# Graph layer and dense masked attention on one core: query columns in thirteen chunks (12 x 484 + 464) in place of fourteen of 448

## The chip, the core and the metric

One NeuronCore of a Trainium2 chip runs the whole kernel. The metric is the time of one execution on the device in microseconds; the median of three runs is compared. The profile is of a further execution.

## What is computed

Two layers on a graph of 6250 nodes with 96 features and 206250 edges. The first normalizes the node features, sums `h[src] + edge_attr` over the edges of each destination and sends the sum through a two-layer perceptron. The second is attention over the same edges, with four heads of 24 features:

```python
scores = jnp.clip(jnp.einsum('ehd,ehd->eh', q, k), -10.0, 10.0)
exp_s = jnp.exp(scores)
norms = jax.ops.segment_sum(exp_s, rows, num_segments=nvar)[rows]
w = exp_s / (norms + 1e-08)
res = jax.ops.segment_sum(w[:, :, None] * v, rows, num_segments=nvar).reshape(nvar, d)
return embeds + res
```

Here `rows` are the edges' sources and `cols` their destinations; the residual `x` is added to what is returned.

## The kernel before, in words

`prelude` and `graph` (the first 1139 us) prepare the nodes, sum the edges, and leave in DRAM a matrix `count_d` with 6272 x 6272 entries: how many edges lead from one node to another. They leave the keys `kb` and values `vb` in SBUF, and the queries `q_d` and the residual rows `xh_d` in DRAM. The change does not touch them.

`attention` then computes the second layer densely, with the counts as weights: 6272 key nodes are 49 tiles (`NT`) of 128, one node per partition, and 6272 query nodes lie along the columns, in 14 chunks (`NC_`) of 448 (`CW`). A chunk goes through all 49 tiles. For one tile the engines do this:

- PE, `scores` (L1184): four matmuls, one per head, keys of the tile against the chunk's queries. Heads 0 and 1 go to `sca`, heads 2 and 3 to one of two halves of `scb`, so `sca` has one buffer and `scb` two. It waits for the clip of the tile before (`clip_a`), which empties `sca`. A matmul stands as two instructions in the trace.
- VectorE: relu of head 3 in place (L1313), the clip of heads 0 and 1 from `sca` to the ring `wa` (L1318), and the weights of heads 2 and 3, a maximum and the product with the counts, from `scb` to the ring `wb` (L1287). These three follow one another in every tile; the relu waits for all four scores, the weights for ACT's exponential.
- ACT: relu of head 2 (L1242), the exponential of heads 2 and 3 (L1246), for which it waits on both relus, and the exponential of heads 0 and 1 in `wa` (L1250), behind the clip.
- POOL: the product of `wa` with the counts (L1270).
- PE, `weigh` (L1197): four matmuls of the values with the weights of the tile three before (`LAG`), added up in `acc` over the 49 tiles. Column 24 of the values is one, so the sum of weights, the denominator, comes with it.
- SP: loads the counts of a tile (128 rows of 448 columns of `count_d`, L1154) into one of seven buffers (`C`), seven tiles ahead, as the products release them. At tile 21 of a chunk it stores the chunk before (L1166), waits for that, and loads the chunk's residual rows (L1159).

At the start of a chunk, the chunk before is finished: VectorE copies `acc` to `accs` at tile 3 (`take`, L1295), PE transposes it behind the scores of tile 5 (`turn`, L1205), VectorE divides behind tile 7 (`divide`, L1300 to L1306: denominator, reciprocal, product), POOL adds the residual behind tile 10 (`add`, L1262). In this form the chunk is four tiles of 112 (`CT`) nodes on the partitions. The last chunk does the same with nothing to run beside it, and its store (L1170, L1172: three tiles of 112 rows and one of 90, as 6250 nodes end there) closes the kernel.

The order is written out by hand in `all_chunks`, the same for each engine: chunk 0, a loop of six passes over a body of two chunks (they use the two halves of `qb`, `acc` and `scb` alternately), and chunk 13 as straight code:

```python
chunk(0, 0, False)
with eng.Fori(0, NC_ // 2 - 1) as i:
    chunk(2 * i + 1, 1, True)
    chunk(2 * i + 2, 0, True)
chunk(NC_ - 1, 1, True)
end(NC_ - 1, 1)
```

Of the kernel before, what the change touches and what calls it, by code (L numbers as in the profile page):

```python
# [1085 lines left out]
def attention(nc, count_d, xh_d, kb, q_d, vb, ident, out):  # L1086
# [11 lines left out]
    with ctx:  # L1098
# [31 lines left out]
        def all_chunks(eng, chunk, end):  # L1130

            chunk(0, 0, False)
            with eng.Fori(0, NC_ // 2 - 1) as i:
                chunk(2 * i + 1, 1, True)
                chunk(2 * i + 2, 0, True)
            chunk(NC_ - 1, 1, True)
            end(NC_ - 1, 1)

        @block.sync
        def _(sp):  # L1140
            def chunk(c, par, after):
                cols = bass.ds(c * CW if isinstance(c, int) else sp.snap(c * CW), CW)
# [18 lines left out]

            def store(c, last):
# [2 lines left out]
                if last == CT:
# [8 lines left out]
            all_chunks(sp, chunk, lambda c, par: store(c, N - c * CW - 3 * CT))  # L1174

        @block.tensor
        def _(pe):
# [12 lines left out]
            def weigh(c, par, t):  # L1190
                n = c * NT + t
                pe.wait_ge(w_b, n + 1)
                pe.wait_ge(w_a, n + 1)
                for pair, w in ((1, wb), (0, wa)):
                    for h in range(2):
                        q = 2 * pair + h
                        last = pe.matmul(acc[32 * q:32 * q + 32, par, 0:CW], vb[:, t, q, :],  # L1197
                                         w[:, ring(t), h, :], start=(t == 0), stop=(t == NT - 1))
                last.then_inc(pv_done, 1)

            def turn(c, par):

                pe.wait_ge(acc_out, c + 1)
                for i in range(4):
                    last = pe.transpose(acc[0:CT, par, i * P:(i + 1) * P], accs[:, i * CT:(i + 1) * CT],  # L1205
                                        ident[:, :])
                last.then_inc(tq_ready, 1)

            def chunk(c, par, after):
                pe.wait_ge(q_in, 16 * (c + 1))  # L1210
                for t in range(NT):
                    n = c * NT + t


# [4 lines left out]
                    scores(t, par)
                    if t >= LAG:  # L1220
                        if t == LAG and after:

                            pe.wait_ge(den_s, 3 * c)
                        weigh(c, par, t - LAG)
                    elif after:
                        weigh(c - 1, 1 - par, NT - LAG + t)
                    if t == LAG + 2 and after:
                        turn(c - 1, 1 - par)

            def end(c, par):  # L1230
                for t in range(NT - LAG, NT):
                    weigh(c, par, t)
                turn(c, par)
            all_chunks(pe, chunk, end)

        @block.scalar
        def _(act):
            def chunk(c, par, after):
                for t in range(NT):
                    n, r = c * NT + t, ring(t)  # L1240
                    act.wait_ge(sc_b, n + 1)
                    act.activation(scb[:, (par + t) % 2, 0, 0:CW], scb[:, (par + t) % 2, 0, 0:CW],  # L1242
# [3 lines left out]
                    act.activation(scb[:, (par + t) % 2, :, 0:CW], scb[:, (par + t) % 2, :, 0:CW],  # L1246
# [3 lines left out]
                    act.activation(wa[:, r, :, :], wa[:, r, :, :], ACT.Exp).then_inc(exp_a, 1)  # L1250
            all_chunks(act, chunk, lambda c, par: None)

        @block.gpsimd
        def _(pool):
# [3 lines left out]
            def add(c):  # L1258

                pool.wait_ge(den_s, 3 * c + 6)  # L1260
                pool.wait_ge(xh_in, 16 * (c + 1))  # L1261
                pool.tensor_tensor(res[:, :, :, :], res[:, :, :, :],  # L1262
                                   xh[:, :, :].rearrange("p t (h d) -> p t h d", h=HEADS), ALU.add).then_inc(o_ready, 1)

            def chunk(c, par, after):
                for t in range(NT):
# [3 lines left out]
                    pool.tensor_tensor(wa[:, r, :, :], wa[:, r, :, :],  # L1270
                                       cnt[:, t % C, :].unsqueeze(1).to_broadcast([P, 2, CW]),
                                       ALU.mult).then_inc(w_a, 1)
                    if t == LAG + 7 and after:
# [4 lines left out]
        def _(dve):
# [3 lines left out]
            def weights(c, par, t):  # L1282
# [4 lines left out]
                dve.scalar_tensor_tensor(out=wb[:, ring(t), :, :], in0=scb[:, (par + t) % 2, :, 0:CW], scalar=REST_LO,  # L1287
                                         in1=cnt[:, t % C, :].unsqueeze(1).to_broadcast([P, 2, CW]),
                                         op0=ALU.max, op1=ALU.mult).then_inc(w_b, 1)

            def take(c, par):
# [3 lines left out]
                dve.tensor_copy(accs[:, :], acc[:, par, 0:CW]).then_inc(acc_out, 1)  # L1295

            def divide(c, par):
                dve.wait_ge(tq_ready, c + 2)
                num = acc[0:CT, par, :].rearrange("p (t h d) -> p t h d", t=4, h=HEADS)
                dve.tensor_tensor(den[:, :, :, :], num[:, :, :, DH:DH + 1], tiny[:, :, :, :], ALU.add).then_inc(den_s, 1)  # L1300
                dve.wait_ge(den_s, 3 * c + 4)
                dve.reciprocal(den[:, :, :, :], den[:, :, :, :]).then_inc(den_s, 1)
# [3 lines left out]
                dve.tensor_tensor(res[:, :, :, :], num[:, :, :, 0:DH],  # L1306
                                  den[:, :, :, :].to_broadcast([CT, 4, HEADS, DH]), ALU.mult).then_inc(den_s, 1)

            def chunk(c, par, after):
                for t in range(NT):  # L1310
                    n, r = c * NT + t, ring(t)
                    dve.wait_ge(sc_b, n + 1)
                    dve.tensor_scalar(scb[:, (par + t) % 2, 1, 0:CW], scb[:, (par + t) % 2, 1, 0:CW], 0.0, None,  # L1313
# [8 lines left out]
                    if after and t == LAG + 4:
                        divide(c - 1, 1 - par)

            def end(c, par):
                take(c, par)
                divide(c, par)
# [23 lines left out]
```

## Time and profile before

| what | value |
|---|---|
| median of three runs | 3112.59 us (3110.37 to 3120.61) |
| the profiled execution | 3118.88 us |
| its span, first to last instruction | 3117.0 us |
| mean granted clock of PE | 0.980 |
| attention's part of the span | from the first L1313 at 1138.8 us to the end, 1978 us |
| one plain chunk of 49 tiles | 138.88 us |

The attention stage is two thirds of the span and a repetition of one pattern, the tile: 686 times 2.80 us. Its rows are therefore read at three scales: windows of whole chunks, groups of instructions by line for the mean of each form, and the timeline of a single tile for the order and the waits. Numbers of the page that cover the whole span mix the stages.

### The profile page before, as it was taken

What the parts mean: (1) busy time and instruction counts of PE and PEld (TensorE: products, weight loads), DVE (VectorE), ACT (ScalarE), POOL (GpSimd) and SP (SyncE); (2) the same over time, 40 slices, a digit from 0 to 9 for tenths busy, and PEclk for the clock granted to TensorE, in tenths of its full rate; (3) what the DMA queues carried; (4) which work ended last, traced back from release to release, by engine and by line L of the source; (5) the groups of instructions that cost most, each with busy time, mean ns of one, the idle gap of its engine ahead of it and who ended that gap; (6) DMA issues with size and microseconds to landing.
All of it is one profiled execution on the core that took longest, in us unless ns stands there. A gap on an engine that the chain in (4) does not pass through costs nothing. (4 is left out here: it accounts for less than half of the span.)

```text
span 3117.0 us, 75553 instructions
## 1 busy us (share of the span) xinstructions
PE 2256.7 (72%) x23929; PEld 1082.0 (35%) x23929; DVE 2657.8 (85%) x3792; ACT 2354.2 (76%) x3739; POOL 1603.4 (51%) x991
## 2 busy tenths in 40 slices
PE   4388888888888866667666666666666666666666
PEld 3277777777777731111111111111111111111111
DVE  5776777777777759999999999999999999999998
ACT  0376777777777758888878888887888888888887
POOL 1411111111111127777767777777777777777776
PEclk9799999999999979999999999999999999999999
DMA  5587777877777733233323333233332333233232
GB/s 157 143 283 259 267 271 270 275 268 269 269 268 268 271 129 83 83 88 88 85 82 87 85 84 86 84 88 86 87 85 84 85 85 86 82 88 88 86 85 59
DMA packets 325587, 450.06 MB, mean 144 GB/s; under 512 B 119217, under 2 KB 286969, under 8 KB 325331
## 3 DMA queue, kind: packets, MB, share of 16 engines
q1 hardware_dynamic: 265628, 282.06, 31.6%
q10 hardware_dynamic: 58903, 163.27, 14.2%
q8 instruction: 122, 2.00, 0.3%
q0 software_dynamic: 800, 1.64, 0.2%
q14 instruction: 134, 1.10, 0.1%
HBM read 268.78 MB, written 178.07 MB: 143 GB/s over the span
## 5 line engine op out<-in xcount | busy, mean ns | idle before, releaser
L1270 POOL TENSOR_TENSOR wa<-wa,counts 128x896 f32<-128x896 f32 x686 | 1429.2, 2083 | 532.9 <-ACT wa L1250 532.9
L1184 PE MATMUL sca<-qb,kb 32*128 32x448 f32 x2744 | 712.5, 595 | 629.5 <-DVE wa L1318 610.5
L1287 DVE SCALAR_TENSOR_TENSOR wb<-scb,counts 128x896 f32<-128x896 f32 x686 | 749.1, 1092 | 71.3 <-issue 6.8
L1246 ACT ACTIVATE scb<-scb 128x896 f32<-128x896 f32 x686 | 618.8, 902 | 162.7 <-DVE scb L1313 162.7
L1318 DVE TENSOR_SCALAR wa<-sca 128x896 f32<-128x896 f32 x686 | 740.9, 1080 | 0.0
L1184 PE MATMUL scb<-qb,kb 32*128 32x448 f32 x2744 | 712.5, 595 | 0.0
L1250 ACT ACTIVATE wa<-wa 128x896 f32<-128x896 f32 x686 | 652.8, 952 | 17.9
L1197 PE MATMUL acc<-wb,vb 128*32 128x448 f32 x2744 | 656.8, 557 | 2.5 <-POOL wa L1270 2.5
L1197 PE MATMUL acc<-wa,vb 128*32 128x448 f32 x2744 | 656.9, 557 | 0.0
L1184 PEld LDWEIGHTS sca<-qb,kb 32*128 32x128 f32 x2744 | 208.4, 185 | 1180.7 <-DVE wa L1318 1145.2
L930 ACT ACTIVATE slab<-grp 128x392 f16<-128x392 f32 x784 | 380.2, 498 | 233.5 <-PE grp L1034 167.9
L1005 PE MATMUL acc<-hpart,slab 128*128 128x288 f16 x2401 | 501.6, 288 | 48.4 <-ACT rowsT L917 48.1
L1242 ACT ACTIVATE scb<-scb 128x448 f32<-128x448 f32 x686 | 362.2, 528 | 161.9 <-PE scb L1184 161.7
L1313 DVE TENSOR_SCALAR scb<-scb 128x448 f32<-128x448 f32 x686 | 433.8, 632 | 28.7 <-PE scb L1184 28.2
L1008 PE MATMUL tp<-ident,slab 128*128 128x128 f16 x2401 | 456.0, 220 | 0.0
L917 ACT ACTIVATE rowsT<-tp 128x512 f32<-128x512 f32 (+1 forms) x637 | 367.0, 576 | 33.6 <-ACT rowsT L917 29.1
L763 DVE TENSOR_TENSOR code_oh<-iota_g,codes 128x784 f16<-128x784 f16 x392 | 221.4, 565 | 143.7 <-PE grp L1034 133.1
L635 POOL TENSOR_TENSOR rel<-dst_w,base 128x20 f32<-128x20 f32 x98 | 26.5, 290 | 608.7 <-DMA dst_w<-dstf_d 608.7
L1034 PE MATMUL grp<-code_oh,lane_oh 128*128 128x98 f16 x3136 | 277.3, 211 | 60.8 <-ACT slab L930 41.5
L1005 PEld LDWEIGHTS acc<-hpart,slab 128*128 128x128 f16 x2401 | 234.3, 98 | 126.2 <-ACT rowsT L917 78.6
L766 DVE TENSOR_TENSOR lane_oh<-place_g,lanes 128x1024 f16<-128x1024 f16 x392 | 277.4, 708 | 0.0
L1197 PEld LDWEIGHTS acc<-wb,vb 128*32 128x32 f32 x2744 | 99.4, 108 | 456.8 <-issue 439.6
(158 smaller groups left out, 1951.9 us busy)
## 6 DMA issues: line engine op xcount, KB each, us to landing
counts<-count_d SPq DMA_DIRECT2D x686, 224.0 KB, 2.5
count_d<-rowsT ACTq DMA_DIRECT2D x294, 512.0 KB, 3.5
attr_w<-in_edge_attr SPq DMA_DIRECT2D x392, 240.0 KB, 3.9
keys_d<-srct SPq DMA_DIRECT2D x1, 6875.0 KB
dst_w<-dstf_d SPq DMA_DIRECT2D x196, 5.0 KB, 4.3
count_d<-rowsT ACTq DMA_DIRECT2D x49, 64.0 KB, 3.3
q_d<-qt SPq DMA_DIRECT2D x49, 64.0 KB, 3.3
qb<-q_d SPq DMA_DIRECT2D x14, 224.0 KB, 2.6
```

Source lines behind the costliest of these rows:

```text
L917: act.activation(rowsT[:, buf, half:half + len(tiles) * P], tp[:, (par + batch) % 2, 0:len(tiles) * P], ACT.Copy).then_inc(tp_used, 1)
L930: act.activation(slab[:, par, :, hg * HG * DW:(hg + 1) * HG * DW].rearrange("p t (w d) -> p t w d", d=DW), grp[:, hg % 2, 0:HG * CODE].rea ...
L1005: pe.matmul(acc[:, par, 0:3 * D], slab[:, par, t, :], hpart[:, t, :, :].rearrange("p a f -> p (a f)"), start=(t == 0), stop=(t == NT - 1), ...
L1008: last = pe.matmul(tp[:, (par + batch) % 2, j * P:(j + 1) * P], slab[:, par, t, :], ident16[:, :], start=True, stop=True)
L1184: last = pe.matmul(bank, kb[32 * q:32 * q + 32, t * P:(t + 1) * P], qb[32 * q:32 * q + 32, par, :], start=True, stop=True)
L1197: last = pe.matmul(acc[32 * q:32 * q + 32, par, 0:CW], vb[:, t, q, :], w[:, ring(t), h, :], start=(t == 0), stop=(t == NT - 1))
L1246: act.activation(scb[:, (par + t) % 2, :, 0:CW], scb[:, (par + t) % 2, :, 0:CW], ACT.Exp, scale=-1.0).then_inc(exp_b, 1)
L1250: act.activation(wa[:, r, :, :], wa[:, r, :, :], ACT.Exp).then_inc(exp_a, 1)
L1270: pool.tensor_tensor(wa[:, r, :, :], wa[:, r, :, :], cnt[:, t % C, :].unsqueeze(1).to_broadcast([P, 2, CW]), ALU.mult).then_inc(w_a, 1)
L1287: dve.scalar_tensor_tensor(out=wb[:, ring(t), :, :], in0=scb[:, (par + t) % 2, :, 0:CW], scalar=REST_LO, in1=cnt[:, t % C, :].unsqueeze(1) ...
L1313: dve.tensor_scalar(scb[:, (par + t) % 2, 1, 0:CW], scb[:, (par + t) % 2, 1, 0:CW], 0.0, None, ALU.max).then_inc(relu_1, 1)
L1318: dve.tensor_scalar(wa[:, r, :, :], sca[:, :, 0:CW], CLIP, -CLIP, ALU.min, ALU.max).then_inc(clip_a, 1)
```

## The change

`CW` becomes 484, `NC_` 13; twelve chunks have 484 columns and the last (`LASTW`) 464. Every access that spanned a chunk's whole buffer gets the width `wd` of its chunk, and every access by its transposed form the width `ct = wd // 4`: 121, and 116 in the last chunk. The loop has five passes; chunk 0, chunk 11 and chunk 12 are straight code. The last store becomes three tiles of 116 rows and one of 94. Buffers that are `CW` wide grow with it.

```diff
-CW = 448
-NC_ = NP // CW
+CW = 484
+NC_ = -(-NP // CW)
 CT = CW // 4
+LASTW = NP - (NC_ - 1) * CW
...
-            chunk(0, 0, False)
-            with eng.Fori(0, NC_ // 2 - 1) as i:
-                chunk(2 * i + 1, 1, True)
-                chunk(2 * i + 2, 0, True)
-            chunk(NC_ - 1, 1, True)
-            end(NC_ - 1, 1)
+            assert NC_ % 2 == 1 and LASTW % 4 == 0
+            chunk(0, 0, False, CW)
+            with eng.Fori(0, (NC_ - 3) // 2) as i:
+                chunk(2 * i + 1, 1, True, CW)
+                chunk(2 * i + 2, 0, True, CW)
+            chunk(NC_ - 2, 1, True, CW)
+            chunk(NC_ - 1, 0, True, LASTW)
+            end(NC_ - 1, 0, LASTW)
...
-                    sp.dma_start(cnt[:, t % C, :], rows[t * P:(t + 1) * P, cols]).then_inc(t_in[t % C], 16)
+                    sp.dma_start(cnt[:, t % C, 0:wd], rows[t * P:(t + 1) * P, cols]).then_inc(t_in[t % C], 16)
                     if t == 3 * C:
                         if after:
-                            store(c - 1, CT)
-
-                        sp.dma_start(xh[:, :, :], xh_d[cols, :].rearrange("(t p) f -> p t f", p=CT)
+                            store(c - 1, CT, CT)
+
+                        sp.dma_start(xh[0:wd // 4, :, :], xh_d[cols, :].rearrange("(t p) f -> p t f", p=wd // 4)
                                      ).then_inc(xh_in, 16)
...
-                    sp.dma_start(out[c * CW:c * CW + 3 * CT, :].rearrange("(t p) f -> p t f", p=CT),
-                                 res3[:, 0:3, :]).then_inc(o_out, 16)
-                    sp.dma_start(out[c * CW + 3 * CT:N, :], res3[0:last, 3, :]).then_inc(o_out, 16)
+                    sp.dma_start(out[c * CW:c * CW + 3 * ct, :].rearrange("(t p) f -> p t f", p=ct),
+                                 res3[0:ct, 0:3, :]).then_inc(o_out, 16)
+                    sp.dma_start(out[c * CW + 3 * ct:N, :], res3[0:last, 3, :]).then_inc(o_out, 16)
...
-                                     qb[32 * q:32 * q + 32, par, :], start=True, stop=True)
+                                     qb[32 * q:32 * q + 32, par, 0:wd], start=True, stop=True)
...
-                                       cnt[:, t % C, :].unsqueeze(1).to_broadcast([P, 2, CW]),
+                                       cnt[:, t % C, 0:wd].unsqueeze(1).to_broadcast([P, 2, wd]),
...
-                dve.tensor_copy(accs[:, :], acc[:, par, 0:CW]).then_inc(acc_out, 1)
+                dve.tensor_copy(accs[:, 0:wd], acc[:, par, 0:wd]).then_inc(acc_out, 1)
...
-                    dve.tensor_scalar(wa[:, r, :, :], sca[:, :, 0:CW], CLIP, -CLIP, ALU.min, ALU.max).then_inc(clip_a, 1)
-                    weights(c, par, t)
+                    dve.tensor_scalar(wa[:, r, :, 0:wd], sca[:, :, 0:wd], CLIP, -CLIP, ALU.min, ALU.max).then_inc(clip_a, 1)
+                    weights(c, par, t, wd)
...
```

## Rows read from the trace of the kernel before

**Rows 1.** Windows of chunks 9, 10, 12: us, busy (count) per engine, PEclk, DMA.

```profile
2408.79:2547.67 138.88, 94.02 (x784) 23.43 (x788) 133.95 (x152) 116.19 (x147) 101.12 (x50) 1.00 0.30 85
...
2547.67:2688.89 141.22, 95.31 (x796) 23.43 (x788) 133.78 (x152) 117.07 (x148) 104.84 (x51) 1.00 0.31 87
...
2827.77:2967.07 139.30, 94.81 (x792) 23.45 (x788) 133.77 (x151) 116.61 (x147) 102.96 (x51) 1.00 0.30 86
```

**Rows 2.** Groups by line, 1150 to 3117 us: count, busy, mean ns, idle before.

```profile
L1270 POOL TENSOR_TENSOR wa<-wa,counts 128x896 f32<-128x896 f32 x684 | 1425.0, 2083 | 523.8 <-ACT wa L1250 523.8
...
L1287 DVE SCALAR_TENSOR_TENSOR wb<-scb,counts 128x896 f32<-128x896 f32 x683 | 745.8, 1092 | 69.7 <-issue 5.4
...
L1318 DVE TENSOR_SCALAR wa<-sca 128x896 f32<-128x896 f32 x683 | 737.6, 1080 | 0.0
...
L1313 DVE TENSOR_SCALAR scb<-scb 128x448 f32<-128x448 f32 x683 | 431.9, 632 | 20.6 <-PE scb L1184 20.1
```

**Rows 3.** Timeline, one tile at full clock: start us, us, engine, line.

```profile
2002.40 0.63 DVE L1313 TENSOR_SCALAR scb<-scb 128x448 f32<-128x448 f32 x1
...
2002.94 1.08 DVE L1318 TENSOR_SCALAR wa<-sca 128x896 f32<-128x896 f32 x1
...
2003.13 0.90 ACT L1246 ACTIVATE scb<-scb 128x896 f32<-128x896 f32 x1 [0.20 <-DVE scb L1313]
...
2004.08 0.65 PE L1184 MATMUL sca<-qb,kb 32*128 32x448 f32 x2 [0.88 <-DVE wa L1318]
...
2004.12 1.09 DVE L1287 SCALAR_TENSOR_TENSOR wb<-scb,counts 128x896 f32<-128x896 f32 x1
...
2004.57 0.54 PE L1184 MATMUL scb<-qb,kb 32*128 32x448 f32 x2
...
2005.21 0.53 ACT L1242 ACTIVATE scb<-scb 128x448 f32<-128x448 f32 x1 [0.20 <-PE scb L1184]
...
2005.21 0.63 DVE L1313 TENSOR_SCALAR scb<-scb 128x448 f32<-128x448 f32 x1
```

**Rows 4.** Chain that ended last, 30 tiles apart: start us, us, what.

```profile
3014.70 0.90 ACT scb L1246
...
3098.83 0.90 ACT scb L1246
```

**Rows 5.** Timeline, VectorE at a chunk's tiles 3 and 4.

```profile
1996.27 0.61 DVE L1295 COPY accs<-acc 128x448 f32<-128x448 f32 x1
...
1996.80 0.62 DVE L1313 TENSOR_SCALAR scb<-scb 128x448 f32<-128x448 f32 x1
```

**Rows 6.** Groups by line, 1150 to 3117 us: short and narrow forms.

```profile
L1197 PE MATMUL acc<-wb,vb 128*32 128x448 f32 x2744 | 656.8, 557 | 2.5 <-POOL wa L1270 2.5
...
L1262 POOL TENSOR_TENSOR res<-res,xh 112x384 f32<-112x384 f32 x14 | 14.1, 1006 | 4.6 <-DVE res L1306 4.6
...
L1205 PE MATMUL acc<-ident,accs 128*112 128x128 f32 x56 | 9.5, 295 | 0.7 <-DVE accs L1295 0.7
...
L1295 DVE COPY accs<-acc 128x448 f32<-128x448 f32 x14 | 8.6, 616 | 3.6 <-PE acc L1197 3.6
...
L1300 DVE TENSOR_TENSOR den<-acc,tiny 112x16 f32<-112x16 f32 x14 | 2.3, 165 | 1.2 <-PE acc L1205 1.2
```

**Rows 7.** Windows, as rows 1: one tile's stretch at half clock.

```profile
2128.24:2131.60 3.36, 3.36 (x16) 0.71 (x16) 2.49 (x3) 2.12 (x3) 2.08 (x1) 0.50 0.07 23
```

**Rows 8.** Timeline: VectorE's relu at the end of that stretch.

```profile
2130.20 0.63 DVE L1313 TENSOR_SCALAR scb<-scb 128x448 f32<-128x448 f32 x1 [0.84 <-PE scb L1184]
```

**Rows 9.** The page, part 6, the counts loads: KB, median us to landing.

```profile
counts<-count_d SPq DMA_DIRECT2D x686, 224.0 KB, 2.5
```

**Rows 10.** DMA queues, 3113.5 to 3116.5 and 0 to 13 us: packets, MB, share.

```profile
q1 hardware_dynamic: 457, 0.16, 22.1%
...
q10 hardware_dynamic: 121, 0.83, 26.5%
```

**Rows 11.** Waits, 1160 to 3100 us: total us, times, longest us.

```profile
DVE scb L1313 <- PE scb L1184: 18.6, 18, 2.2
```

More of the change, by code:

```diff
@@ L1130, in all_chunks, with chunk @@
         def all_chunks(eng, chunk, end):
-            chunk(0, 0, False)
-            with eng.Fori(0, NC_ // 2 - 1) as i:
-                chunk(2 * i + 1, 1, True)
-                chunk(2 * i + 2, 0, True)
-            chunk(NC_ - 1, 1, True)
-            end(NC_ - 1, 1)
+            assert NC_ % 2 == 1 and LASTW % 4 == 0
[6 more added lines that the diff above has]
+            end(NC_ - 1, 0, LASTW)
         @block.sync
         def _(sp):
-            def chunk(c, par, after):
-                cols = bass.ds(c * CW if isinstance(c, int) else sp.snap(c * CW), CW)
+            def chunk(c, par, after, wd):
+                cols = bass.ds(c * CW if isinstance(c, int) else sp.snap(c * CW), wd)
                 if after:
@@ L1153, in chunk, with store @@
                         sp.wait_ge(w_b, n - C + 1)
[L1154 removed]
+                    sp.dma_start(cnt[:, t % C, 0:wd], rows[t * P:(t + 1) * P, cols]).then_inc(t_in[t % C], 16)
                     if t == 3 * C:
                         if after:
[L1157 to L1159 removed]
+                            store(c - 1, CT, CT)
+                        sp.dma_start(xh[0:wd // 4, :, :], xh_d[cols, :].rearrange("(t p) f -> p t f", p=wd // 4)
                                      ).then_inc(xh_in, 16)
[L1162 removed]
+            def store(c, ct, last):
                 sp.wait_ge(o_ready, c + 1)
                 res3 = res[:, :, :, :].rearrange("p t h d -> p t (h d)")
[L1165 removed]
+                if last == ct:
                     sp.dma_start(out[bass.ds(c * CW, CW), :].rearrange("(t p) f -> p t f", p=CT),
@@ L1169, in store @@
                 else:
-                    sp.dma_start(out[c * CW:c * CW + 3 * CT, :].rearrange("(t p) f -> p t f", p=CT),
-                                 res3[:, 0:3, :]).then_inc(o_out, 16)
-                    sp.dma_start(out[c * CW + 3 * CT:N, :], res3[0:last, 3, :]).then_inc(o_out, 16)
+                    sp.dma_start(out[c * CW:c * CW + 3 * ct, :].rearrange("(t p) f -> p t f", p=ct),
+                                 res3[0:ct, 0:3, :]).then_inc(o_out, 16)
+                    sp.dma_start(out[c * CW + 3 * ct:N, :], res3[0:last, 3, :]).then_inc(o_out, 16)
                     sp.wait_ge(o_out, 16 * (c + 2))
-            all_chunks(sp, chunk, lambda c, par: store(c, N - c * CW - 3 * CT))
+            all_chunks(sp, chunk, lambda c, par, wd: store(c, wd // 4, N - c * CW - 3 * (wd // 4)))
         @block.tensor
@@ L1196, in weigh, with turn, chunk @@
                         q = 2 * pair + h
-                        last = pe.matmul(acc[32 * q:32 * q + 32, par, 0:CW], vb[:, t, q, :],
-                                         w[:, ring(t), h, :], start=(t == 0), stop=(t == NT - 1))
+                        last = pe.matmul(acc[32 * q:32 * q + 32, par, 0:wd], vb[:, t, q, :],
+                                         w[:, ring(t), h, 0:wd], start=(t == 0), stop=(t == NT - 1))
                 last.then_inc(pv_done, 1)
-            def turn(c, par):
+            def turn(c, par, ct):
                 pe.wait_ge(acc_out, c + 1)
                 for i in range(4):
-                    last = pe.transpose(acc[0:CT, par, i * P:(i + 1) * P], accs[:, i * CT:(i + 1) * CT],
+                    last = pe.transpose(acc[0:ct, par, i * P:(i + 1) * P], accs[:, i * ct:(i + 1) * ct],
                                         ident[:, :])
                 last.then_inc(tq_ready, 1)
-            def chunk(c, par, after):
+            def chunk(c, par, after, wd):
                 pe.wait_ge(q_in, 16 * (c + 1))
@@ L1218, in chunk @@
                         pe.wait_ge(w_b, n - 1)
-                    scores(t, par)
+                    scores(t, par, wd)
                     if t >= LAG:
@@ L1223, in chunk, with end @@
                             pe.wait_ge(den_s, 3 * c)
-                        weigh(c, par, t - LAG)
+                        weigh(c, par, t - LAG, wd)
                     elif after:
-                        weigh(c - 1, 1 - par, NT - LAG + t)
+                        weigh(c - 1, 1 - par, NT - LAG + t, CW)
                     if t == LAG + 2 and after:
-                        turn(c - 1, 1 - par)
-            def end(c, par):
+                        turn(c - 1, 1 - par, CT)
+            def end(c, par, wd):
                 for t in range(NT - LAG, NT):
-                    weigh(c, par, t)
-                turn(c, par)
+                    weigh(c, par, t, wd)
+                turn(c, par, wd // 4)
             all_chunks(pe, chunk, end)
@@ L1237, in _, with chunk @@
         def _(act):
-            def chunk(c, par, after):
+            def chunk(c, par, after, wd):
                 for t in range(NT):
@@ L1245, in chunk @@
                     act.wait_ge(relu_1, n + 1)
-                    act.activation(scb[:, (par + t) % 2, :, 0:CW], scb[:, (par + t) % 2, :, 0:CW],
+                    act.activation(scb[:, (par + t) % 2, :, 0:wd], scb[:, (par + t) % 2, :, 0:wd],
                                    ACT.Exp, scale=-1.0).then_inc(exp_b, 1)
                     act.wait_ge(clip_a, n + 1)
-                    act.activation(wa[:, r, :, :], wa[:, r, :, :], ACT.Exp).then_inc(exp_a, 1)
-            all_chunks(act, chunk, lambda c, par: None)
+                    act.activation(wa[:, r, :, 0:wd], wa[:, r, :, 0:wd], ACT.Exp).then_inc(exp_a, 1)
+            all_chunks(act, chunk, lambda c, par, wd: None)
         @block.gpsimd
@@ L1256, in _, with add, chunk @@
             pool.memset(tiny[:, :, 2:4, :], 1e-8 * EXP_LO).then_inc(tiny_set, 1)
-            def add(c):
+            def add(c, ct):
                 pool.wait_ge(den_s, 3 * c + 6)
                 pool.wait_ge(xh_in, 16 * (c + 1))
-                pool.tensor_tensor(res[:, :, :, :], res[:, :, :, :],
-                                   xh[:, :, :].rearrange("p t (h d) -> p t h d", h=HEADS), ALU.add).then_inc(o_ready, 1)
-            def chunk(c, par, after):
+                pool.tensor_tensor(res[0:ct, :, :, :], res[0:ct, :, :, :],
+                                   xh[0:ct, :, :].rearrange("p t (h d) -> p t h d", h=HEADS), ALU.add).then_inc(o_ready, 1)
+            def chunk(c, par, after, wd):
                 for t in range(NT):
@@ L1280, in _, with weights @@
             dve.wait_ge(tiny_set, 2)
-            def weights(c, par, t):
+            def weights(c, par, t, wd):
                 n = c * NT + t
@@ L1286, in weights, with take, divide, chunk @@
                 dve.wait_ge(pv_done, n - R + 1 + CREDIT)
-                dve.scalar_tensor_tensor(out=wb[:, ring(t), :, :], in0=scb[:, (par + t) % 2, :, 0:CW], scalar=REST_LO,
-                                         in1=cnt[:, t % C, :].unsqueeze(1).to_broadcast([P, 2, CW]),
+                dve.scalar_tensor_tensor(out=wb[:, ring(t), :, 0:wd], in0=scb[:, (par + t) % 2, :, 0:wd], scalar=REST_LO,
+                                         in1=cnt[:, t % C, 0:wd].unsqueeze(1).to_broadcast([P, 2, wd]),
                                          op0=ALU.max, op1=ALU.mult).then_inc(w_b, 1)
-            def take(c, par):
+            def take(c, par, wd):
                 dve.wait_ge(pv_done, (c + 1) * NT + CREDIT)
                 dve.wait_ge(tq_ready, c + 1)
-                dve.tensor_copy(accs[:, :], acc[:, par, 0:CW]).then_inc(acc_out, 1)
-            def divide(c, par):
+                dve.tensor_copy(accs[:, 0:wd], acc[:, par, 0:wd]).then_inc(acc_out, 1)
+            def divide(c, par, ct):
                 dve.wait_ge(tq_ready, c + 2)
-                num = acc[0:CT, par, :].rearrange("p (t h d) -> p t h d", t=4, h=HEADS)
-                dve.tensor_tensor(den[:, :, :, :], num[:, :, :, DH:DH + 1], tiny[:, :, :, :], ALU.add).then_inc(den_s, 1)
+                num = acc[0:ct, par, :].rearrange("p (t h d) -> p t h d", t=4, h=HEADS)
+                dve.tensor_tensor(den[0:ct, :, :, :], num[:, :, :, DH:DH + 1], tiny[0:ct, :, :, :], ALU.add).then_inc(den_s, 1)
                 dve.wait_ge(den_s, 3 * c + 4)
-                dve.reciprocal(den[:, :, :, :], den[:, :, :, :]).then_inc(den_s, 1)
+                dve.reciprocal(den[0:ct, :, :, :], den[0:ct, :, :, :]).then_inc(den_s, 1)
                 dve.wait_ge(den_s, 3 * c + 5)
                 dve.wait_ge(xh_in, 16 * (c + 1))
-                dve.tensor_tensor(res[:, :, :, :], num[:, :, :, 0:DH],
-                                  den[:, :, :, :].to_broadcast([CT, 4, HEADS, DH]), ALU.mult).then_inc(den_s, 1)
-            def chunk(c, par, after):
+                dve.tensor_tensor(res[0:ct, :, :, :], num[:, :, :, 0:DH],
+                                  den[0:ct, :, :, :].to_broadcast([ct, 4, HEADS, DH]), ALU.mult).then_inc(den_s, 1)
+            def chunk(c, par, after, wd):
                 for t in range(NT):
@@ L1312, in chunk @@
                     dve.wait_ge(sc_b, n + 1)
-                    dve.tensor_scalar(scb[:, (par + t) % 2, 1, 0:CW], scb[:, (par + t) % 2, 1, 0:CW], 0.0, None,
+                    dve.tensor_scalar(scb[:, (par + t) % 2, 1, 0:wd], scb[:, (par + t) % 2, 1, 0:wd], 0.0, None,
                                       ALU.max).then_inc(relu_1, 1)
@@ L1317, in chunk, with end @@
                     dve.wait_ge(pv_done, n - R + 1 + CREDIT)
-                    dve.tensor_scalar(wa[:, r, :, :], sca[:, :, 0:CW], CLIP, -CLIP, ALU.min, ALU.max).then_inc(clip_a, 1)
-                    weights(c, par, t)
+                    dve.tensor_scalar(wa[:, r, :, 0:wd], sca[:, :, 0:wd], CLIP, -CLIP, ALU.min, ALU.max).then_inc(clip_a, 1)
+                    weights(c, par, t, wd)
                     if after and t == LAG:
-                        take(c - 1, 1 - par)
+                        take(c - 1, 1 - par, CW)
                     if after and t == LAG + 4:
[L1323 to L1327, printed above, removed]
+                        divide(c - 1, 1 - par, CT)
+            def end(c, par, wd):
+                take(c, par, wd)
+                divide(c, par, wd // 4)
             all_chunks(dve, chunk, end)
```

16 lines of the change are left out of this document (8 added, 8 removed).

## The prediction

> **What bounds the kernel now.** The change touches only the attention stage, so I first cut that stage into its chunks with the windows view. A chunk without a clock dip or a loop edge lasts 138.88 us, and VectorE is busy for 133.95 us of it; PE is busy 94 us, ACT 116 us, POOL 101 us, the DMA engines 30% [rows 1]. The groups by line then give the price of each form: VectorE runs three per tile, 632, 1080 and 1092 ns [rows 2]. Their sum, 2.80 us, equals the time of a tile: in the chain of waits, 30 tiles stand 84.13 us apart, 2.804 us each [rows 4]. It looks as if VectorE alone were the bound. The timeline of one tile says otherwise, and the reader should lay two loops through it [rows 3].
>
> Loop A goes through the scores. Relu at 2002.40, clip 0.54 later, 1.08 of clip, 0.06 to the next tile's first score matmul at 2004.08, 1.03 until the last one ends (2004.57 + 0.54), 0.10 to the next relu at 2005.21: 2.81. Loop B goes through the exponential. Relu at 2002.40, exp 0.73 later, 0.90 of exp, 0.09, then 1.09 of the weights instruction (the line named wb), again 2.81. Two rows tell which one holds. ACT's relu waits for the scores alone, and it starts at the same 2005.21, released by PE [rows 3]. And where nothing holds VectorE, it starts an instruction 0.08 before the one ahead has ended (1996.27 + 0.61 against 1996.80) [rows 5]; in the steady tile the relu starts 0.08 later than that, right as the weights end. So A binds, B and VectorE have 0.08 or more to spare, and the attention time is the number of tiles times loop A, plus what stands at chunk and loop edges.
>
> **The change, part by part.** The columns stay 6272, so per-column work is the same; what goes is the fixed part of each of 49 tiles of a chunk. Tiles: 14 x 49 = 686 before; 12 x 49 = 588 of 484 columns and 49 of 464 after.
>
> Cost of 36 more columns in loop A. VectorE: between 16 and 448 elements a form goes from 165 to 616 ns [rows 6], 1.044 ns per element; the relu grows by 36 elements, 0.038 us, the clip by 72 (two heads), 0.075 us. PE: the score matmuls take 1.03 us per tile; no row has them at another width. The nearest rows are the 128- and 448-column forms, 295 and 557 ns [rows 6], 0.82 ns per column, and a score runs two such in a row: 36 x 2 x 0.82 = 0.059 us. From above, a tile in wholly proportional matmuls would grow by 1.03 x 36 / 448 = 0.083 us; and where a stretch was granted 0.50 of the clock, 1.2 GHz of 2.4 [rows 7], the relu behind its scores started 0.84 us late [rows 8], so 0.84 of the 1.03 are clocked work, 0.068 us if all of that follows columns. I take 0.064, between the first and the last. Sum 0.177: 2.981 us per tile, 2.883 for the 464-column tiles (16 / 36 of the growth).
>
> Tiles together: 588 x 2.981 + 49 x 2.883 = 1894.1 against 686 x 2.804 = 1923.5: **29.4 us less**. By the two ends for PE (0.059, 0.083) it is 32.5 or 17.8 less.
>
> Loop B grows by 0.038 + 0.059 (72 x (0.90 - 0.53) / 448 us, from ACT's two forms [rows 3]) + 0.075 = 0.172 from 2.73: 2.90, still inside A. POOL: (2083 - 1006) / (896 - 384) = 2.10 ns per element [rows 2, 6], so 2.083 + 0.151 = 2.23 of 2.98. ACT's 116.19 / 49 = 2.37 [rows 1] grows by 0.15. PE's 94.02 / 49 = 1.92 grows by 0.13. None becomes the bound.
>
> Chunk ends. A chunk of 138.88 holds 49 x 2.804 = 137.40, so each boundary (the accumulator's copy, transposes, division on VectorE) adds 1.48. There are 13 with a chunk behind them before, 12 after; each copy grows 0.04, the divisions work on the same elements per partition: **1.0 us less**. The loop body is two chunks; chunk 10, which ends in a jump back, has 141.22, chunk 12, the loop's last, 139.30, chunk 9 138.88 [rows 1]. A pass thus costs 0.42 and its jump 1.92. Passes go from six to five, jumps from five to four: **2.3 us less**. The additional straight-line chunk I cost at nothing: its instructions are fetched while a tile of 2.98 us runs; if that cover fails, the price is about one pass's 0.42.
>
> Transfers. A counts load grows from 224 to 242 KB per tile of 2.98 us, the same share of the engines; it lands in 2.5 us [rows 9] and is issued seven buffers ahead, some 20 us, so it stays hidden, also if row starts at 1936-byte steps cost it half as much again. The x rows and stores change their partitions from 112 to 121 and, in the last chunk, to 116 and 94. The final store has nothing to hide it. Its packets: 3 x 112 + 90 = 426 data rows, while the queue shows 457 [rows 10]; 31 others = 16 + 15. At the start, 121 packets for a load of 110 partitions [rows 10]: 11 others. I read them as one closing packet per DMA engine in use, the engines dividing the partitions evenly: 112 by 16, 90 by 15, 110 by 11. Then 116 go to 4 engines, 94 to 2. A packet takes 0.221 x 16 x 3.0 / 457 = 0.023 us. Busiest engine now 21 + 6 = 27 packets, 0.6 us; then 87 + 47 = 134, 3.1 us if the two stores share engines, 87, 2.0, if not. Bounds: nothing (16 engines as now) and 9.6 (all 442 on one). I take **2.0 us more**. Stores in mid-run go to 11 engines, 44 packets, 1.0 us instead of 0.6; SP waits for them with counts seven tiles ahead, so nothing. The last chunk's x rows (464 on 4 engines, 2.7 us) are needed a chunk later.
>
> The Trainium skill, "DMA: Bandwidth & Descriptors", section "Why a DMA increments its semaphore by 16 and not by 1", says that a transfer gets the largest number of engines up to 16 that divides both sides' outermost size, and that each posts one increment. The 31 and the 11 agree. By this rule the sum has the 2 us; by a rule of 16 engines always it would be 2 us lower.
>
> Sum: -29.4 - 1.0 - 2.3 + 2.0 = -30.7. The profiled execution took 3118.9, its span 3117.0; the median of the runs is 3112.6, 6.3 lower. Against the profiled execution that gives 3088.2, against the median **3082 us**, which I predict, 1.0% less. A measurement of this kernel can tell about 0.3% (9 us) from no change.
>
> **Rivals.** First, the scores cost more per column than the narrow rows say (their form reads 32 rows, 32*128, the narrow rows 128). For it: no row has the form at another width. Then 0.083, 17.8 less on tiles and 19 in all: 3094.
>
> Second, on the slower side: PE's clock. Before, 18 relus waited for scores, 18.6 us together [rows 11]; the five jumps explain some 10 us, the other 13 or so are tiles at half clock, 0.84 each [rows 8], seen behind the long PE gaps of jumps and divisions. A wider tile lengthens PE's gap behind the weighing (now 2.80 - 1.92 = 0.88, then 0.93). If that tipped the clock in ordinary tiles too, 30.7 / 0.84 = 37 more of the 637 tiles at half clock cancel the gain, 48 make it slower beyond 0.3%, and half of all tiles give 3082 + 267 = 3349. Against it: PE's busy share is 68% now and 2.05 / 2.98 = 69% then, and undisturbed chunks show 1.00 [rows 1].
>
> The Trainium skill, "TensorE: Matmul & The Clock Gate", Part 1, says that a gate sets the array's clock by how busy it has lately been. The half clock right behind a jump [rows 7] agrees; by that rule an unchanged share keeps the clock.
>
> Third, POOL's multiply takes the bound, if buffers at 1936-byte steps slow it. Break-even is a tile of about 3.03 us, so 2.23 must become 3.03, 36% over its line. No row hints at it. Fourth, transfers on 11 engines come late and stall tiles: 12 chunks of a few us, 3100 to 3120.
>
> **How the numbers follow.** Forecast 0.76; dearer scores 0.13; clock 0.04; POOL 0.03; transfers 0.04. Faster: the first two and some of the transfers, 0.90. Same 0.05, slower 0.05. The range: low end 3 us for the cheap PE slope, 2 for the tail and 5 for fewer dips, 3072; high end the dear slope (3094) and 5 for more dips, 3099.
>
> **What would show it.** In the profile after: clip near 1155, weights near 1167, relu near 670, exp near 962, POOL near 2234 ns; tiles 2.98 us apart; scores near 1.09 from first to last; a plain chunk of 49 x 2.981 + 1.5 = 147.6 us; VectorE's relu still starting with ACT's; 442 + 6 packets in the final store, ending some 2 us later. Wrong: tiles of 3.00 or more, PE's clock under 0.97 in plain chunks, or VectorE waiting for counts.

## The result, and the profile after

Six runs of the changed kernel have a median of 3077.8 us (3076.6 to 3081.6), six of the kernel before 3111.5 (3108.0 to 3120.6): a ratio of 0.9881, 95% interval 0.9863 to 0.9899, 33.7 us or 1.1% less. The prediction said 3082, in 3072 to 3099, and 30.7 less.

First the windows view of the kernel after: chunk 1 (a plain one), chunk 4 (ends in a jump back), chunk 10 (the loop's last) and chunk 12 (464 columns). Columns as in [rows 1]: us, busy (count) per engine, PEclk, DMA share, GB/s.

```profile
1283.51:1430.90 147.39, 100.74 (x792) 23.52 (x788) 143.25 (x151) 124.00 (x147) 110.97 (x51) 1.00 0.32 88
1729.67:1879.35 149.68, 101.43 (x796) 23.53 (x788) 143.07 (x151) 124.35 (x148) 112.78 (x51) 1.00 0.31 88
2624.54:2772.35 147.81, 100.74 (x792) 23.54 (x789) 143.08 (x151) 123.89 (x147) 110.91 (x51) 1.00 0.32 87
2920.37:3062.90 142.53, 97.82 (x796) 23.49 (x788) 138.18 (x151) 119.90 (x147) 106.83 (x51) 1.00 0.29 77
```

A plain chunk takes 147.39 in place of 138.88 [rows 1]: 8.51 us more for 36 columns, once less often. The groups by line of the kernel after, attention alone (count | busy us, mean ns | idle before), show each form at its new width:

```profile
L1273 POOL TENSOR_TENSOR wa<-wa,counts 128x968 f32<-128x968 f32 x585 | 1313.2, 2245 | 452.1 <-ACT wa L1253 452.1
L1290 DVE SCALAR_TENSOR_TENSOR wb<-scb,counts 128x968 f32<-128x968 f32 x584 | 681.3, 1167 | 50.1 <-issue 4.4
L1321 DVE TENSOR_SCALAR wa<-sca 128x968 f32<-128x968 f32 x584 | 675.2, 1156 | 0.0
...
L1249 ACT ACTIVATE scb<-scb 128x968 f32<-128x968 f32 x584 | 561.8, 962 | 142.4 <-DVE scb L1316 142.4
L1316 DVE TENSOR_SCALAR scb<-scb 128x484 f32<-128x484 f32 x583 | 390.8, 670 | 14.1 <-PE scb L1187 11.5 <-issue 2.2
```

The lines are those of [rows 2], three further down in the code; the prediction had 2234, 1167, 1155, 962 and 670 ns. The timeline of one tile of the kernel after is read like [rows 3]; the first two rows are relus earlier in the same chunk, 15 tiles apart:

```profile
1905.85 0.66 DVE L1316 TENSOR_SCALAR scb<-scb 128x484 f32<-128x484 f32 x1
...
1950.50 0.67 DVE L1316 TENSOR_SCALAR scb<-scb 128x484 f32<-128x484 f32 x1
...
1992.18 0.67 DVE L1316 TENSOR_SCALAR scb<-scb 128x484 f32<-128x484 f32 x1
...
1992.76 1.16 DVE L1321 TENSOR_SCALAR wa<-sca 128x968 f32<-128x968 f32 x1
1992.94 0.96 ACT L1249 ACTIVATE scb<-scb 128x968 f32<-128x968 f32 x1 [0.21 <-DVE scb L1316]
...
1993.97 0.67 PE L1187 MATMUL sca<-qb,kb 32*128 32x484 f32 x2 [0.93 <-DVE wa L1321]
...
1993.99 1.17 DVE L1290 SCALAR_TENSOR_TENSOR wb<-scb,counts 128x968 f32<-128x968 f32 x1
...
1994.49 0.57 PE L1187 MATMUL scb<-qb,kb 32*128 32x484 f32 x2
...
1995.15 0.56 ACT L1245 ACTIVATE scb<-scb 128x484 f32<-128x484 f32 x1 [0.20 <-PE scb L1187]
1995.15 0.67 DVE L1316 TENSOR_SCALAR scb<-scb 128x484 f32<-128x484 f32 x1
```

A tile is 44.65 / 15 = 2.977 us. Loop A: 0.58 from relu to clip, 1.16 of clip, 0.05, 1.09 of scores (1993.97 to 1994.49 + 0.57), 0.09 to the next relu. Loop B: 0.76 to the exponential, 0.96, 0.09, 1.17. Both add up to the tile again, as before; that is why the experiments begin there.

Where the 33.7 us come from, with the two profiles (spans 3117.0 and 3075.1, 41.9 apart, of which 4.9 lie ahead of attention and are scatter, see below):

| part | predicted | measured | from |
|---|---|---|---|
| tiles | -29.4 | -31.9 | 588 x 2.977 + 49 x 2.881 against 1923.5 |
| chunk ends | -1.0 | -1.0 | 147.39 - 49 x 2.977 = 1.52, 12 times, against 13 x 1.48 |
| passes and jumps | -2.3 | -2.5 | 5 x 0.42 + 4 x 1.87 against 6 x 0.42 + 5 x 1.92 |
| final store | +2.0 | +2.0 | issue to end of span 4.9 us in place of 2.9 |
| waits of the relu for PE's scores, apart from jumps | 0 | -2.8 | 11.5 + 2.2 - 4 x 1.87 against 18.6 - 5 x 1.92 |

The 2.881 us of a 464-column tile is read from the chain of waits, where the exponentials at 2988.73 and 3057.88 are 24 tiles apart. The line on the store counts from its first issue to the end of the span (3117.0 before, 3075.1 after); the row before and the row after:

```profile
3114.11 0.35 SPq L1170 DMA_DIRECT2D out_x<-res  x1
```

```profile
3070.16 0.29 SPq L1173 DMA_DIRECT2D out_x<-res  x1
```

The last line of the table comes from the waits view after, to be held against [rows 11]:

```profile
DVE scb L1316 <- PE scb L1187: 11.5, 12, 1.9
...
DVE scb L1316 <- issue: 2.2, 1, 2.2
```

The parts sum to -36.2; attention itself became 37.0 shorter (41.9 - 4.9), which leaves 0.8 that I have not placed. The medians, 33.7 apart, hold other executions with other clock dips and other first stages.

### The profile page after: what moved, and what is told of

Its sections match the earlier page's. It is cut to its first block and busy times, and to the rows that moved or that the text cites. A ratio compares the mean times of both kernels' runs of the same rounds, so it can differ in the third digit from the quotient of the medians.

```text
span 3075.1 us, 72581 instructions
## 1 busy us (share of the span) xinstructions
PE 2228.7 (72%) x23141; PEld 1057.2 (34%) x23141; DVE 2639.9 (86%) x3641; ACT 2328.4 (76%) x3592; POOL 1601.5 (52%) x941
## 5 line engine op out<-in xcount | busy, mean ns | idle before, releaser
L1273 POOL TENSOR_TENSOR wa<-wa,counts 128x968 f32<-128x968 f32 (+1 forms) x637 | 1425.7, 2238 | 498.9 <-ACT wa L1253 498.9
L1187 PE MATMUL sca<-qb,kb 32*128 32x484 f32 (+1 forms) x2548 | 696.5, 623 | 615.7 <-DVE wa L1321 598.6
L1290 DVE SCALAR_TENSOR_TENSOR wb<-scb,counts 128x968 f32<-128x968 f32 (+1 forms) x637 | 741.1, 1163 | 56.0 <-issue 5.8
L1321 DVE TENSOR_SCALAR wa<-sca 128x968 f32<-128x968 f32 (+1 forms) x637 | 734.4, 1153 | 0.0
L1249 ACT ACTIVATE scb<-scb 128x968 f32<-128x968 f32 (+1 forms) x637 | 611.1, 959 | 154.6 <-DVE scb L1316 154.6
L1187 PE MATMUL scb<-qb,kb 32*128 32x484 f32 (+1 forms) x2548 | 696.5, 623 | 0.0
L1253 ACT ACTIVATE wa<-wa 128x968 f32<-128x968 f32 (+1 forms) x637 | 642.0, 1008 | 26.3
L1200 PE MATMUL acc<-wb,vb 128*32 128x484 f32 (+1 forms) x2548 | 645.5, 585 | 2.5 <-POOL wa L1273 2.5
L1200 PE MATMUL acc<-wa,vb 128*32 128x484 f32 (+1 forms) x2548 | 645.5, 585 | 0.0
L1316 DVE TENSOR_SCALAR scb<-scb 128x484 f32<-128x484 f32 (+1 forms) x637 | 426.0, 669 | 23.7 <-PE scb L1187 21.1
```

The source lines that it names most:

```text
L1200: last = pe.matmul(acc[32 * q:32 * q + 32, par, 0:wd], vb[:, t, q, :], w[:, ring(t), h, 0:wd], start=(t == 0), stop=(t == NT - 1))
L1249: act.activation(scb[:, (par + t) % 2, :, 0:wd], scb[:, (par + t) % 2, :, 0:wd], ACT.Exp, scale=-1.0).then_inc(exp_b, 1)
L1253: act.activation(wa[:, r, :, 0:wd], wa[:, r, :, 0:wd], ACT.Exp).then_inc(exp_a, 1)
L1273: pool.tensor_tensor(wa[:, r, :, 0:wd], wa[:, r, :, 0:wd], cnt[:, t % C, 0:wd].unsqueeze(1).to_broadcast([P, 2, wd]), ALU.mult).then_inc(w ...
L1290: dve.scalar_tensor_tensor(out=wb[:, ring(t), :, 0:wd], in0=scb[:, (par + t) % 2, :, 0:wd], scalar=REST_LO, in1=cnt[:, t % C, 0:wd].unsque ...
L1316: dve.tensor_scalar(scb[:, (par + t) % 2, 1, 0:wd], scb[:, (par + t) % 2, 1, 0:wd], 0.0, None, ALU.max).then_inc(relu_1, 1)
```

## Experiments

The theory: loop A binds a tile, its length is a fixed part plus a share per column, and the change saves the fixed part of 49 tiles. The rivals: loop B binds (clip and scores only look tied to it), or VectorE's three instructions alone do. All but two kernels are edits of the changed kernel.

**Half an exponential.** `L1249` works on the first half of the columns of heads 2 and 3; the rest keeps the relu's value.

```diff
-act.activation(scb[:, (par + t) % 2, :, 0:wd], scb[:, (par + t) % 2, :, 0:wd],
+act.activation(scb[:, (par + t) % 2, :, 0:wd // 2], scb[:, (par + t) % 2, :, 0:wd // 2],
```

> The exponential of heads 2 and 3 works on the first half of each chunk's columns only; the other half goes on as it came from the relu. That shortens loop B by about 0.40 us (962 to some 560 ns) and leaves loop A (relu, clip, scores of the next tile) as it is. Theory, loop A binds: tiles stay at 2.977 us, the whole within 3 us of 3078. Rival, loop B binds: tiles fall at least to what the next loop allows, 2.90 or less, so 50 us or more off the whole.

The timeline of two tiles of this run:

```profile
2481.11 0.67 DVE L1316 TENSOR_SCALAR scb<-scb 128x484 f32<-128x484 f32 x1 [0.17 <-PE scb L1187]
...
2481.87 0.56 ACT L1249 ACTIVATE scb<-scb 128x484 f32<-128x484 f32 x1 [0.21 <-DVE scb L1316]
...
2484.09 0.67 DVE L1316 TENSOR_SCALAR scb<-scb 128x484 f32<-128x484 f32 x1 [0.17 <-PE scb L1187]
```

The exponential went from 0.96 to 0.56 and the tile stayed: 2.98. With loop B out of the way the profile now says so itself: every relu waits 0.17 for the scores. So loop A binds, not B. The whole came to 3063.5 us in one run, 14 below the changed kernel, not within 3 of it: the part of my expectation on the whole was wrong. Chunks are shorter at their edges (a plain one 146.98, one with a jump 148.59, against 147.39 and 149.68 above), and by the lengths of their scores 7 tiles ran at half clock in place of 14. Twelve chunks 0.41 shorter, four jumps a further 0.68 cheaper and seven fewer slow tiles at 0.84 [rows 8] make 13.5 us. Why the edges got shorter was not tested; that loop B's slack takes in part of a stall is a guess. The count of slow tiles differs between executions of the same attention code too (11 in the run with the cut store below).

**Half a clip.** The clip and the exponential behind it work on the first half of the columns of heads 0 and 1; the other half of their weights is zero.

```diff
+pool.memset(wa[:, :, :, :], 0.0).then_inc(tiny_set, 1)
...
-dve.tensor_scalar(wa[:, r, :, 0:wd], sca[:, :, 0:wd], CLIP, -CLIP, ALU.min, ALU.max).then_inc(clip_a, 1)
+dve.tensor_scalar(wa[:, r, :, 0:wd // 2], sca[:, :, 0:wd // 2], CLIP, -CLIP, ALU.min, ALU.max).then_inc(clip_a, 1)
```

> The clip of heads 0 and 1, and their exponential behind it, work on the first half of each chunk's columns only (the rest of the ring is set to zero once). The clip is in loop A and not in loop B. Theory, loop A binds with loop B 0.08 behind it: tiles go from 2.977 to 2.90 us and no further, 50 us off, 3028. Rival, loop B binds: tiles stay at 2.977.

3024.8 us in one run, 53 less. The timeline:

```profile
2480.74 1.17 DVE L1291 SCALAR_TENSOR_TENSOR wb<-scb,counts 128x968 f32<-128x968 f32 x1 [0.58 <-issue]
...
2481.82 0.66 DVE L1317 TENSOR_SCALAR scb<-scb 128x484 f32<-128x484 f32 x1
...
2484.71 0.66 DVE L1317 TENSOR_SCALAR scb<-scb 128x484 f32<-128x484 f32 x1
```

The tile is 2.89, and the relu starts 0.09 before the weights end (2480.74 + 1.17 against 2481.82), the overlap of [rows 5]. Half of the clip, 0.50 us, was taken away and 0.09 came back: loop B is next, as far behind as predicted. VectorE's own sum, 0.5 shorter here, binds nothing.

**Scores of heads 2 and 3 first.** They write `scb`, which the clip does not read, so only the other two wait for the clip.

```diff
-for q, bank in enumerate(banks):
+for q, bank in ((2, banks[2]), (3, banks[3]), (0, banks[0]), (1, banks[1])):
+    if q == 0 and clipped:
+        pe.wait_ge(clip_a, n)
...
-if t > 0 or after:
-    pe.wait_ge(clip_a, n)
```

> The scores of heads 2 and 3 are issued ahead of those of heads 0 and 1 and no longer wait for the clip. Theory, loop A binds: the relu is no longer behind clip and scores, so loop B is next at 2.90 us a tile, 50 us off, if a pair of score matmuls costs half of four. If a pair takes as long as four side by side, PE needs about 1.06 + 1.06 + 0.92 = 3.04 us or more per tile and becomes the bound: 40 to 140 us slower. Rival, VectorE's three instructions are the bound by themselves: tiles stay at 2.977.

One run took 3027.0 us. The timeline and the window of chunk 11:

```profile
2000.92 1.16 DVE L1321 TENSOR_SCALAR wa<-sca 128x968 f32<-128x968 f32 x1
...
2001.21 1.08 PE L1189 MATMUL scb<-qb,kb 32*128 32x484 f32 x4
...
2002.13 1.08 PE L1189 MATMUL sca<-qb,kb 32*128 32x484 f32 x4
2002.16 1.17 DVE L1290 SCALAR_TENSOR_TENSOR wb<-scb,counts 128x968 f32<-128x968 f32 x1
...
2003.14 0.60 PE L1202 MATMUL acc<-wb,vb 128*32 128x484 f32 x2
...
2003.24 0.66 DVE L1316 TENSOR_SCALAR scb<-scb 128x484 f32<-128x484 f32 x1
...
2004.10 0.67 PE L1189 MATMUL scb<-qb,kb 32*128 32x484 f32 x2
```

```profile
2730.81:2873.82 143.01, 141.79 (x792) 37.54 (x796) 138.96 (x152) 119.30 (x148) 111.11 (x50) 1.00 0.33 90
```

The tile is 2.89 us, 51 us less in all, the first of my two cases; but not for the reason I gave it. A pair of scores takes 1.08, as long as the four took side by side, and PE is busy 141.79 of 143.01 us. Only the starts follow one another more closely than I had added up: 0.92 + 1.01 + 0.96 = 2.89, not 3.04. The half clip gave the same 2.89 with PE at 70%, and the rows here name loop B again: the scores that the relu at 2003.24 needs ended at 2002.29 (2001.21 + 1.08), 0.95 earlier, and it starts 0.09 before the weights end, as in the half clip; the scores of heads 0 and 1 in turn start 0.05 behind the clip, as before the edit. PE is nearly full beside it, so how much a shorter loop B would still gain was not tried.

**The same edit on the kernel before**, 14 chunks of 448.

> The kernel before, fourteen chunks of 448, with the scores of heads 2 and 3 first, so that the bound is loop B (or PE), not loop A. Theory, what the change saves is the fixed part of 49 tiles whichever loop binds: tiles of 2.804 - 0.08 = 2.725 us, 686 x 2.725 = 1869 against 588 x 2.887 + 49 x 2.79 = 1834 in the run with 484 columns; so 3027 + 35 = 3062, and the chunk ends and the jump on top, 3065. Rival, the gain of the wider chunk belongs to loop A alone: within 10 us of 3027.

One run: 3058.4 us, 7 below the 3065 expected. A plain chunk takes 134.59 (143.01 with 484 columns), PE again at 99%:

```profile
2911.22:3045.81 134.59, 132.74 (x796) 37.16 (x796) 129.88 (x152) 111.84 (x147) 103.23 (x51) 1.00 0.29 79
```

With loop A gone, going from 448 to 484 columns still saves 3058.4 - 3027.0 = 31 us. So the gain does not hang on which loop binds; it is the fixed part of the tiles that are no longer run, as any of these loops has one.

**Twelve chunks of 512 and one of 128**, the same 637 tiles.

```diff
-CW = 484
+CW = 512
```

> Twelve chunks of 512 columns and one of 128: the same 637 tiles. Theory, a tile is 0.651 us plus 4.806 ns per column (from 2804 at 448 and 2977 at 484): 588 x 3.112 + 49 x 1.266 = 1892 us for the tiles, the same as with 484 and 464 (1892); the last chunk drains faster and is stored by 16 engines, some 5 us off, 3073. Rival, narrow tiles have a floor of their own that the line does not show, such as 2.0 us: 36 us slower, 3109.

3080.8 us over five runs, ratio 0.9897 to the kernel before (0.9882 to 0.9912), so slower than the 3073 that I expected and 3 us behind 484 (5 by the two ratios, whose intervals overlap). The windows of chunk 11, of the 128-column chunk, and of that chunk's two parts:

```profile
2841.45:2995.19 153.74, 105.16 (x796) 23.46 (x788) 150.37 (x152) 129.96 (x148) 116.31 (x50) 1.00 0.28 81
2995.19:3071.61 76.42, 65.50 (x792) 33.62 (x788) 52.63 (x152) 46.39 (x147) 38.21 (x51) 0.58 0.15 43
...
2995.19:3007.90 12.71, 8.98 (x140) 4.25 (x136) 10.29 (x31) 8.03 (x27) 8.10 (x9) 1.00 0.18 50
3007.90:3071.60 63.70, 56.50 (x656) 29.37 (x656) 42.34 (x121) 38.36 (x122) 30.10 (x42) 0.50 0.15 42
```

The timeline, two relus of the first part and two of the second:

```profile
3001.10 0.29 DVE L1316 TENSOR_SCALAR scb<-scb 128x128 f32<-128x128 f32 x1
...
3002.37 0.30 DVE L1316 TENSOR_SCALAR scb<-scb 128x128 f32<-128x128 f32 x1
...
3030.83 0.30 DVE L1316 TENSOR_SCALAR scb<-scb 128x128 f32<-128x128 f32 x1 [0.30 <-PE scb L1187]
...
3032.41 0.30 DVE L1316 TENSOR_SCALAR scb<-scb 128x128 f32<-128x128 f32 x1 [0.31 <-PE scb L1187]
```

The wide tiles fall on the line: (153.74 - 1.4) / 49 = 3.11 us, 3.112 expected. The narrow ones don't as a whole: 76.42 / 49 = 1.56 where the line has 1.27. But for its first 12.7 us that chunk was granted the full clock, and there a tile is 1.27 (3001.10 to 3002.37; some are longer, with work of the chunk before in between). From 3007.90 to its end it was granted 0.50, 1.2 GHz, and a tile is 1.58, the relu waiting 0.3 for the scores: those of a tile took 0.81 us there, where 1.09 less 356 columns at 0.06 / 36 us is 0.50, and 0.50 is what they took in the first part. So the line holds at 128 columns too while the clock does; the slow clock cost 40 tiles 0.31 each, 12 us. The shorter tail (8.4 us from the last relu to the end of the span, 15.1 with 484) gave back 6.6, more than the 5 expected.

**The loop written out**, all 13 chunks straight code.

```diff
-with eng.Fori(0, (NC_ - 3) // 2) as i:
+for i in range((NC_ - 3) // 2):
     chunk(2 * i + 1, 1, True, CW)
     chunk(2 * i + 2, 0, True, CW)
```

> The loop over ten chunks is written out, so all 13 chunks are straight code. Theory (a jump back costs some 2.0 us, a pass over the loop body 0.47, straight code nothing): 4 x 2.0 + 5 x 0.47 = 10 us off, 3068. Rival, straight code pays for fetching what the loop fetched once: no gain, or up to 0.5 us a chunk, 3078 to 3084.

3066.8 us over five runs, ratio 0.9852 (0.9837 to 0.9866): 11.0 less than the changed kernel, 9 by the two ratios, and 10.6 in attention by the two profiles (from its first relu to the end of the span, 1130.8 to 3061.4 in place of 1133.9 to 3075.1). A straight chunk (window of chunk 4) takes 0.13 more than the loop's plain one, where the loop had 0.42 a pass and 1.87 a jump:

```profile
1724.18:1871.70 147.52, 100.74 (x792) 23.54 (x789) 143.18 (x151) 124.01 (x147) 110.81 (x51) 1.00 0.31 88
```

By these prices 4 jumps and 5 passes, less 10 chunks at 0.13, make 8.3 us; besides, 9 tiles have slow scores in place of 14. Straight code is nearly free here, and the 2.5 us that the change saved by one pass and one jump less are of this kind.

**The final store cut in four.**

```diff
+for lo, hi in ((0, 112), (112, ct)):
+    sp.dma_start(body[lo:hi, :, :], res3[lo:hi, 0:3, :]).then_inc(o_out, 16)
+for lo, hi in ((0, 80), (80, last)):
+    sp.dma_start(tail[lo:hi, :], res3[lo:hi, 3, :]).then_inc(o_out, 16)
```

> The final store is cut into four: 112 and 4 partitions of the first three tiles, 80 and 14 of the last, so that by the reading of closing packets 16, 4, 16 and 14 engines work. Theory: the busiest engine has 30 packets, some 0.7 us, in place of 134; closing packets are 50 in place of 6; the last packet leaves about 1.9 us earlier behind the first issue, two issues of 0.35 us being added. Rival, the number of engines is not what made the tail longer: the last packet 0.7 us later for the two issues.

The queue's packets in the last microseconds, of the kernel after and of this run (packets, MB, share of 16 engines):

```profile
q1 hardware_dynamic: 448, 0.17, 13.2%
```

```profile
q1 hardware_dynamic: 492, 0.17, 14.0%
```

Both have 442 data rows. The others are 6 = 4 + 2 and 50 = 16 + 4 + 16 + 14, as expected, where the kernel before had 31 = 16 + 15 [rows 10]. By the packets' own times, from the start of the first data row to the start of the last, the store lasts 3.15 us in the kernel after, 1.31 in this run, 0.88 in the kernel before: 134 packets on the busiest engine in 3.15 us are 0.0235 each, the 0.023 of the prediction. From the first issue to the end of the span it is 3.0 us (3072.78 to 3075.8) in place of 4.9, the 1.9 that I expected:

```profile
3072.78 0.77 SPq L1176 DMA_DIRECT2D out_x<-res  x2
```

The whole, 3077.6 in one run, is too coarse to show that.

**The kernel before once more**, for a second profile.

> The kernel before, unchanged, for a second profile. The stage ahead of attention, which the change does not touch, took 1138.9 us in the first profile and 1130.8 to 1137.6 in those of the changed kernel and its variants. If that is scatter from execution to execution, the start of attention lies anywhere in 1130 to 1139 again; if the change had made that stage faster, it lies at 1138 or later. Tiles 2.804 us either way.

```profile
L1313 DVE TENSOR_SCALAR scb<-scb x686: 622/633/633, 1133.5 to 3097.5; 128x448 f32<-128x448 f32 x172
```

Attention starts at 1133.5 us here, with the code unchanged, against 1138.8 in the first profile and 1133.9 in that of the changed kernel. The 4.9 us ahead of attention are scatter.

**All together**: scores first, written out, store in four.

> The three gains together on the changed kernel: scores of heads 2 and 3 first, the loop written out, the final store cut in four. If they add up: 3078 - 51 - 11 - 1 = 3015. Rival, part of the written-out loop's gain was in stalls that the freed relu no longer feels (in the run with scores first a jump may cost less): 3019 to 3027.

3009.5 us over five runs (3008.2 to 3011.7), ratio 0.9668 to the kernel before (0.9655 to 0.9681). The gains add up and a little more (3015 expected); it beats both kernels.

## Why the prediction was right

- **What binds.** Loop A was named by two rows, ACT's relu starting with VectorE's and VectorE's missing overlap [rows 3, 5]. Half an exponential changed no tile, half a clip took 0.09 off it; both say the same. The chain of waits would have misled here: it went through the exponential and the weights, loop B, as their end and the scores' end fall on the same instant, and the view gives the instruction before on its own engine.
- **What a tile grows by.** Predicted 0.177 us, measured 0.173 (2.977 - 2.804). VectorE's part held to 1 ns (clip 1156, relu 670). PE's was 1.09 - 1.03 = 0.06, at the low bound of 0.059, where I took 0.064; this is the mis-sized term, 0.004 us a tile, 2.5 us of the whole. The bound from the 128- and 448-column forms was the right one to take, though they read 128 rows and the scores 32; the one from the half clock was too high, as of its 0.84 us of clocked work the measured growth gives only 448 x 0.06 / 36 = 0.75 to the columns. The Trainium skill, "FP8 and Floating Point Precision", section "TensorE Precision Notes", says that true fp32 takes four passes through the array; an estimate from it, 36 columns x 4 at 2.4 GHz, is 0.060, and the trace agrees. That page would have given the better value.
- **Loop B, POOL, ACT.** 0.172 of growth predicted for B, 2.715 to 2.887 measured in the two runs with scores first (tile times from the relus' starts); POOL 2234 predicted, 2245 measured. No other engine came near.
- **Chunk ends, passes, jumps.** As in the table, within 0.2 us.
- **The final store.** +2.0 predicted, +2.0 measured, for the reason given: engines divide the partitions evenly. That the size fits so well is in part luck. The prediction had two cases, 2.5 more with shared engines and 1.4 without, and took 2.0 between them; the packets show the shared case (2.3 from first to last), of which 0.3 came back elsewhere in the tail. The Trainium skill, "DMA: Bandwidth & Descriptors", section "Why a DMA increments its semaphore by 16 and not by 1", has this rule, and the 6 and 50 closing packets agree with it.
- **The clock.** I counted it at nothing, with 5 us in the range; the relu's waits gave 2.8 us. 18 tiles had scores over a quarter longer than usual before and 14 after; second profiles of the same attention code have 16 (the kernel before once more) and 11 (the cut store). The rival that a wider tile would tip PE's clock did not come about for wide tiles (1.00 in every plain chunk above). At the other end the clock did fall: the 128-column tiles ran at 0.50 from 3007.90 us on. One reading of the prediction was rough: 10 us of jumps and 13 tiles at 0.84 make 20.9, more than the 18.6 of [rows 11], so not every such tile lost the whole 0.84.
- **The other rivals.** Dearer scores would have shown as 1.11 in place of 1.09. Transfers on 11 engines held up no tile: the only waits of SP that answer to them, for the store ahead of the x rows, stay under 3 us, with counts seven tiles ahead.

## What to carry to other kernels

Where a stage repeats one tile, write its time as fixed part plus share per column: here 0.65 us + 4.81 ns per column (from 2.804 at 448 and 2.977 at 484). Columns being given, only the number of tiles counts, so the gain comes with the width that needs one chunk less; 512 columns with the same number of tiles brought nothing more, and by the line evening out the widths would not either (not run). When two loops through a tile have the same length in the trace, shorten one step that lies in only one of them; and look at what a wait covers that it need not, here the scores of two heads that waited for a clip of the others, worth more than the change itself.

## What was not expected of the hardware

- Two score matmuls on two strips of 32 rows take as long as four on four strips (1.08 us a pair, 1.09 the four), so issuing them two and two doubles the time of the scores (PE's busy time of a chunk went from 100.7 to 141.8 us), and it still paid.
- A chunk of 49 tiles of 128 columns fell to a granted clock of 0.50 after 12.7 us, behind a gap of 1.28 us on PE, and stayed there for 63.7 us with PE busy 56.5 of them; the wide tiles beside it ran at 1.00 with PE busy 105.2 of 153.7 us.
- A jump back in this loop costs 1.9 us; a chunk as straight code costs 0.13 more than a plain one inside the loop (147.52 and 147.39 us).
